# A gated delta-rule scan on one core: block outputs summed by the tensor engine, other work placed in other sub-blocks

**Trace summary.** The page is one execution under the profiler, slowest core; times in us unless marked ns, Lnnn a source line. Parts: engine busy times, 40 slices in busy tenths (PEclk is TensorE's granted clock), DMA queues, the critical chain, the costliest instruction groups (busy, mean ns, idle before and its releaser), DMA issues. The chain is left out here.

```text
span 8808.3 us, 87476 instructions
## 1 busy us (share of the span) xinstructions
PE 6480.5 (74%) x27344; PEld 4214.1 (48%) x27344; DVE 5165.6 (59%) x7070; ACT 2555.6 (29%) x4568; POOL 2223.1 (25%) x2410
## 2 busy tenths in 40 slices
PE   2888756666666666665988996854427989898799
PEld 1766534444444444443545882322216832222587
DVE  2888856666666666665655322378887743333322
ACT  1222222332323232332432211144421223333121
POOL 0555454554545454552110110100000000000011
PEclk6999877777777777777998997865555578888899
DMA  4333332222222222222121003211102211111200
GB/s 150 117 137 137 133 74 56 65 48 56 65 54 62 54 56 65 54 51 86 43 71 51 29 22 134 72 36 29 29 8 61 58 39 29 39 29 22 103 29 27
DMA packets 626830, 545.37 MB, mean 62 GB/s; under 512 B 460721, under 2 KB 537009, under 8 KB 593329
## 3 DMA queue, kind: packets, MB, share of 16 engines
q1 hardware_dynamic: 626528, 541.45, 21.8%
HBM read 380.02 MB, written 161.35 MB: 61 GB/s over the span
## 5 line engine op out<-in xcount | busy, mean ns | idle before, releaser
L885 POOL TENSOR_TENSOR ffn_hid_low<-ffn_hid,ffn_hid_high 128x512 fp32r<-128x512 f32 x128 | 164.6, 1286 | 3564.6 <-ACT ffn_hid_high L875 3564.6
L297 PE MATMUL proj_acc<-proj_xn,proj_w 128*128 128x512 f32 x3072 | 730.3, 401 | 124.6 <-ACT proj_decay L343 90.2
L2283 PE MATMUL attend_ot<-attend_e,attend_v 128*64 128x512 f32 (+3 forms) x1280 | 679.8, 621 | 93.2 <-ACT attend_e L2310 93.2
L297 PEld LDWEIGHTS proj_acc<-proj_xn,proj_w 128*128 128x128 f32 x3072 | 595.3, 194 | 259.7 <-ACT proj_decay L343 93.2
L390 DVE SCALAR_TENSOR_TENSOR proj_y<-proj_raw,proj_cw,proj_y 128x2048 f32<-128x2048 f32 x144 | 575.5, 3996 | 19.1 <-DVE proj_y L386 3.0
L1907 PE MATMUL csum_sc<-csum_qk 96*128 96x512 f32 (+3 forms) x640 | 289.1, 568 | 395.4 <-ACT csum_e L1931 350.0
L1369 PE MATMUL scan_tr_ps<-scan_idt,scan_U 128*128 128x128 f32 x384 | 154.2, 402 | 432.4 <-DVE scan_U L1559 432.3
L1284 PE MATMUL scan_bc_ps<-scan_stage,scan_ones 128*128 128x512 f32 x512 | 448.9, 976 | 11.8 <-POOL scan_stage L1461 9.4
L1461 POOL TENSOR_TENSOR scan_stage<-scan_X,scan_k 128x384 f32<-128x384 f32 (+3 forms) x448 | 438.1, 1014 | 11.1 <-ACT scan_k L1139 11.1
L938 DVE TENSOR_TENSOR ffn_hid<-ffn_gate,ffn_l 128x512 f32<-128x512 f32 x128 | 88.1, 688 | 582.5 <-PE ffn_l L821 351.8
L1951 DVE TENSOR_REDUCE csum_mx<-csum_sc 128x1 f32<-128x2048 f32 (+15 forms) x256 | 327.4, 1284 | 144.2 <-PE csum_sc L1910 144.1
(11 more groups left out here) (228 smaller groups left out, 15306.7 us busy)
## 6 DMA issues: line engine op xcount, KB each, us to landing
scan_abar<-decays SPq DMA_DIRECT2D x64, 1024.0 KB, 6.3
csum_qk<-qk SPq DMA_DIRECT2D x96, 256.0 KB
cmax_qk<-qk SPq DMA_DIRECT2D x96, 256.0 KB
attend_qk<-qk SPq DMA_DIRECT2D x96, 256.0 KB
proj_beta_rows<-beta SPq DMA_DIRECT2D x16, 1024.0 KB, 8.1
stream_k<-proj_res SPq DMA_DIRECT2D x16, 1024.0 KB, 3.9
stream_beta_k<-proj_resb SPq DMA_DIRECT2D x16, 1024.0 KB, 3.9
stream_beta_v<-proj_resb SPq DMA_DIRECT2D x16, 1024.0 KB, 3.8
```

The source lines that it names most:

```text
L297: mm = pe.matmul(acc[:, (j * TT + t) % 8, :], w[:, u, wh, j, k, :], xn[:, xh, k, t * TOK:(t + 1) * TOK], start=(p == 0 and k == 0), stop=( ...
L885: pool.tensor_tensor(hid_low[:, x % 2, :], hid[:, x % 2, :], hid_high[:, x % 2, :].bitcast(F32), ALU.subtract).then_inc(low_done, 1)
L2283: pe.matmul(ot[:, g % 2, lo:TOK], v[:, u, kt, :], e[:, x % RINGS, lo:TOK], start=(kt == 0), stop=(x == last_of[g])).then_inc(summed, 1)
```

**Old kernel.**

- median of 3 runs: 8813.1 us (8812.46 to 8828.77)
- profiled execution: 8810.11 us, of which the span from first to last instruction is 8808.3 us
- busy over the span: PE 6480.5 us, weight loads 4214.1, DVE 5165.6, ACT 2555.6, POOL 2223.1
- mean granted clock of PE: 0.789
- scan, correction reductions: 512, the first starting at 1153.3 us, the last at 4084.8 us

**Reference program.**

```python
def step(St, inp):
    kt, qt, vt, at, bt = inp
    Sk = jnp.einsum('bhij,bhj->bhi', St, kt)
    err = Sk - vt
    Sn = at[..., None] * St - (bt[..., None] * err)[..., None] * kt[:, :, None, :]
    ot = jnp.einsum('bhij,bhj->bhi', Sn, qt)
    return (Sn, ot)
_, outs = jax.lax.scan(step, S0, (tfirst(k), tfirst(q), tfirst(v), tfirst(a), beta.transpose(1, 0, 2)))
```

**Patch.** The reduction `out_sum` is gone from DVE. In its place PE multiplies the identity with the five products and lets PSUM add them, in the first 256 columns of `bc_ps`; the product from `z_ps` is double-buffered for that, and the products that are zero for later tokens are left out by narrowing the matmul. Both sums of a pair stand in the odd sub-block: that of the previous pair's odd sub-block at its start, that of the even one after `cross` 2. `bc_ps` is now shared among spreads, sums and key transposes, so their waits change: spread 3 of a pair moves into the even sub-block of the pair itself, spreads 0 and 1 of the next pair stay in the even one, spread 2 goes after `cross` 1 of the odd one. ACT's copies and POOL's scaling of `Pq` follow (`scale_pq`, three products that were in `prepare`), and the fourth fill of `stage_products` is made at the start of the even sub-block. The projection stands after `cross` 1 (even) or `cross` 0 (odd), the turn-back before the transposes of U in the odd one, and both Gram blocks ahead of `cross` 3. On DVE the even sub-block's output products move from before block 3 to before block 2, and the scaling of state quarters 0 and 1 to before blocks 2 and 3 of the odd sub-block.

The diff, cut to its core (DVE's and PE's order, the new functions, the queues that meet on `bc_ps`):

```diff
@@ def relay_a
                 reach(act, u_done, 8 * (q - 1))
+                reach(act, oq_step, NOQ * (q - 1))
@@ ACT body
                 if e == 0:
+                    if not is_first(p):
+                        spread(it, pu, 3)
                     if left >= 2:
                         relay_a(it, pu + 1)
...
-                    if not is_first(n):
-                        copy_o(it, u - 1)
                     turn_z(n + 1)
-                    evacuate(n, e, 3)
                     if left >= 2:
                         spread(it, pu + 1, 1)
+                    evacuate(n, e, 3)
                 else:
+                    if not is_first(p):
+                        copy_o(it, u - 2)
                     if left >= 4:
                         relay(it, pu + 2)
                     if left >= 1:
+                        turn_z(n + 1)
+                        turn_kt(p)
                         spread(it, pu + 1, 2)
+                        copy_g(it, pu + 1)
                     copy_o(it, u - 1)
                     if left >= 1:
-                        spread(it, pu + 1, 3)
-                        turn_kt(p)
-                        copy_g(it, pu + 1)
-                        turn_z(n + 1)
                         evacuate(n, e, 3)
@@ PE
+            def sum_outputs(n, z):
+
+                pe.wait_ge(op_done, n + 1)
+                pe.wait_ge(oz_done, n + 1)
+                pe.matmul(o_ps, idt[:, :], OP[:, SUB_T + z, :], start=True, stop=False)
+                for s in range(SUB_T):
+                    at = s * 4 * H
+                    mm = pe.matmul(o_ps[:, at:], idt[:, :], OP[:, s, at:], start=False, stop=s == SUB_T - 1)
+                mm.then_inc(o_summed, 1)
...
-                if e == 0 and not is_first(p):
-                    update_state(p, (0, 1))
+                if e == 0:
+                    if not is_first(p):
+                        update_state(p, (0, 1))
+                        spread(it, pu, 3)
+                elif not is_first(p):
+                    pe.wait_ge(bc_evac, 4 * (p + 1) + 2 if left >= 1 else 4 * p + 4)
+                    sum_outputs(n - 2, 1)
                 turn_u(n, e, c, 0)
...
+                    if left >= 2:
+                        spread(it, pu + 1, 0)
                 elif left >= 1:
-                    spread(it, pu + 1, 2)
+                    project_state(it, u + 1, range(4))
+                    turn_k(p, pu)
                 turn_u(n, e, c, 1)
...
                 cross(n, e, z, 1)
+                if e == 0:
+                    project_state(it, u + 1, range(4))
+                elif left >= 1:
+                    spread(it, pu + 1, 2)
                 if left >= 1:
                     gram_next(it, u, (2, 3))
+                turn_u(n, e, c, 2)
+                cross(n, e, z, 2)
                 if e == 0:
                     if left >= 2:
-                        spread(it, pu + 1, 0)
...
+                        spread(it, pu + 1, 1)
+                else:
+                    if left >= 1:
+                        pe.wait_ge(bc_evac, 4 * (p + 1) + 3)
+                    else:
+                        pe.wait_ge(o_copied, 2 * p)
+                    sum_outputs(n - 1, 0)
+                    if left >= 1:
+                        turn_back(it, u + 1)
                 if left >= 1:
-                    project_state(it, u + 1, (2, 3) if e == 0 else range(4))
                     turn_u(n, e, c, 3)
-                    if e == 0 and left >= 2:
-                        spread(it, pu + 1, 1)
-                    turn_back(it, u + 1)
+                    if e == 0:
+                        turn_back(it, u + 1)
                     gram_block(it, u + 1, 0)
+                    gram_block(it, u + 1, 1)
                     cross(n, e, z, 3)
-                    gram_block(it, u + 1, 1)
@@ POOL body
-                if u % 2 == 0 and left >= 2:
-                    prepare(it, u // 2 + 1)
-                if u % 2 == 1 and left >= 4:
-                    stage_products(it, u // 2 + 2)
+                pu = u // 2
+                if u % 2 == 0:
+                    if left >= 2:
+                        stage_products(it, pu + 1, (4,))
+                    if not is_first(it * PAIRS + pu):
+                        scale_pq(it, pu, 2)
+                    if left >= 2:
+                        prepare(it, pu + 1)
+                else:
+                    if left >= 1:
+                        scale_pq(it, pu + 1, 0)
+                    if left >= 4:
+                        stage_products(it, pu + 2, (1, 2, 3))
+                    if left >= 1:
+                        scale_pq(it, pu + 1, 1)
@@ DVE body
-                if not first and e == 1:
-                    out_products(c, 0, 1 - z)
-                    out_sum(n - 1, 1 - z)
+                if e == 1:
+                    out_products(n - 1, p, c, 0, 1 - z)
...
                     scale_u(late(c, 0, BLOCK_T), late(c, 0, BLOCK_T), d16[:, c, 1], first_scaled)
+                    if left >= 1:
+                        scale_state(p, 0)
+                elif not first:
+                    out_products(n - 1, p - 1, 1 - c, 1, 1 - z)
...
                     mask_next(n, e)
-                if not first and e == 0:
-                    out_products(1 - c, 1, 1 - z)
-                    out_sum(n - 1, 1 - z)
-                if e == 1 and left >= 1:
-                    scale_state(p, 0)
+                    if e == 1:
+                        scale_state(p, 1)
```

More of the change, by code:

```diff
@@ L1034, in scan_phase @@
         pre_step = sem("pre_step")
+        oq_step = sem("oq_step")
         g_copied = sem("g_copied")
@@ L1279, in spread @@
                 pe.wait_ge(staged, NSTAGE * q + (2, 4, 5, 7)[f])
-                if f == 0 and not (isinstance(q, int) and q < 2):
-                    pe.wait_ge(kt_evac, q - 1)
+                if f == 2 and not is_first(q):
+                    pe.wait_ge(kt_evac, q)
+                elif f == 3 and not is_first(q):
+                    pe.wait_ge(o_copied, 2 * q - 1)
                 else:
@@ L1477, in stage_products @@
                                            (8, 1, 0, 0, 3), (12, 1, 1, 1, 4), (15, 1, 3, 3, 4)):
+                    if fill not in fills:
+                        continue
                     n = SUB_T - t0
@@ L1495, in prepare @@
                 reach(pool, first_scaled, q - 1)
+                reach(pool, oq_step, NOQ * (q - 1))
                 mul(D[:, span(1, 0):span(1, 3)], D[:, span(0, 0):span(0, 3)], D[:, span(0, 1):span(0, 4)]).then_inc(pre_step, 1)
+                after(1)
+                mul(D[:, span(2, 0):span(2, 2)], D[:, span(1, 0):span(1, 2)], D[:, span(0, 2):span(0, 4)]).then_inc(pre_step, 1)
+                after(2)
+                mul(D[:, span(3, 0)], D[:, span(2, 0)], D[:, span(0, 3)]).then_inc(pre_step, 1)
@@ new lines, in prepare @@
+                after(3)
+                whole = D[:, span(3, 0)].rearrange("p (e a two) h -> p e a two h", e=2, two=2)
+                mul(d8[:, c], whole[:, :, :, 0], whole[:, :, :, 1]).then_inc(pre_step, 1)
+                after(4)
+                mul(d16[:, c], d8[:, c, :, 0], d8[:, c, :, 1]).then_inc(pre_step, 1)
+                after(5)
+                mul(d32[:, c], d16[:, c, 0], d16[:, c, 1]).then_inc(pre_step, 1)
+                pool.wait_ge(bc_evac, 4 * q + 1)
+                mul(K[:, 1:3], K[:, 1:3], D[:, span(0, 1):span(2, 1):5]).then_inc(pre_step, 1)
@@ L1504, in prepare @@
                 mul(tmp[:, 0:2], K[:, 3:6:2], K[:, 0:4:3]).then_inc(pre_step, 1)
-                after(5)
-                whole = D[:, span(3, 0)].rearrange("p (e a two) h -> p e a two h", e=2, two=2)
-                mul(d8[:, c], whole[:, :, :, 0], whole[:, :, :, 1]).then_inc(pre_step, 1)
+                after(7)
                 mul(tmp[:, 2], K[:, 5], K[:, 1]).then_inc(pre_step, 1)
-                after(8)
+                after(10)
                 add(K[:, 1:5:3], K[:, 1:5:3], tmp[:, 0:2]).then_inc(pre_step, 1)
-                after(7)
@@ L1526, in prepare, with scale_pq @@
                 mul(wt[:, 5], K[:, 5], v[:, 2]).then_inc(pre_step, 1)
[L1527 removed]
+                after(17)
                 add(w[:, 1:4], wt[:, 0:3], v[:, 1:4]).then_inc(pre_step, 1)
[L1529 to L1530 removed]
+                after(20)
+                add(w[:, 2:4], w[:, 2:4], wt[:, 3:5]).then_inc(pre_step, 1)
                 after(21)
[L1532 to L1534 removed]
                 add(w[:, 3], w[:, 3], wt[:, 5]).then_inc(pre_step, 1)
+            def scale_pq(it, pu, step):
+                it, pu = pair_of(it, pu)
+                q, c = it * PAIRS + pu, pu % 2
+                D = pr[:, c]
+                pool.wait_ge(bc_evac, 4 * q + 2 + step)
+                if step == 0:
+                    out, by = Pq[:, c, 2, 3], D[:, span(0, 3)]
+                elif step == 1:
+                    out, by = Pq[:, c, 0, 1:4], D[:, span(0, 1):span(2, 1) + 1:5]
+                else:
```

(7 more changed lines are left out.)

73 lines of the change are left out of this document (28 added, 45 removed).

**Outcome.** The edit saved 2.9% of the run time.

The changed kernel takes **8555.4 us**, the median of 4 runs (8540.6 to 8586.7), against 8812.8 (8809.3 to 8828.8) for the kernel before beside it: ratio 0.9709, interval 0.9679 to 0.9739, so 257 us less. The forecast was 8430, the range 8280 to 8690; the measured time stands at the upper end of the forecast's own part of that range, 8280 to 8554, about a microsecond beyond it. The profiled execution took 8560.45 us, 8558.6 of it span.

What follows compares the result with a forecast made beforehand. A PE-DVE chain in the scan bounds the kernel, 45.9 us a pair. Odd 17.9, even 19.6, branch 0.5 make 38.0, with clock mix 39.9; saving 6.0 x 64 = 384 gives 8430 us, range 8280 to 8690.

Steps and rivals of the forecast that it cites:

- the forecast's own part of that range: Whole kernel: 8280 to 8554 us, from 37.5 us a pair to 41.9 with half the path at each clock level.
- The sums were on the chain: Scan, DVE: output sums of 2.42 us (odd) and 2.31 (even) delay the next link; forecast chance 0.78.
- The chain in the new order: Scan sub-blocks walked link by link at the high clock level: odd 17.9 us, even 19.6 us.
- The loss by the copies: Even sub-block: DVE's scalings wait for ACT's late state copies; block 1 at +6.6 instead of +3.9, a loss of 2.7 us.
- The loop branch: Scan loop, once in four pairs: block 0 waits 1.70 us for nothing shown, adding about 0.5 us a pair.
- The scalings in the even sub-block: DVE's scalings of state quarters 2 and 3, 0.65 us each, waiting for ACT's state copies.
- POOL in DVE's way: Rival, odd sub-block: five DVE operations each wait out a POOL staging instruction; 43.6 us a pair, 8666 us; chance 0.13.
- The low level's price of the narrow pieces: PE's narrow matmuls take 1.3 times as long at the low clock level (1.38 / 1.06).
- the first sum: Odd sub-block start, PE: 896 columns priced at 2.1 us, between 1.86 and 3.34.
- The clock: PE: three quarters of the path at the high level, giving 39.9 us a pair; a clock above 0.8 as sign.
- The even sum hidden: Rival: the turn-back wait grows as block 3 comes earlier, even sub-block stays 24.4 us; 8685 us; chance 0.05.
- PE as the bound: Rival: PE's own work, all at the low clock level, takes 46.7 us a pair; 8864 us, slower; chance 0.04.

Runs made afterwards that it cites:

- which the run leaves beside POOL: Changed kernel with ACT's copies of state quarters 0 and 1 put ahead of spread 3's copies and the decay relay: 8387.7 us, ratio 0.9511.
- the run with all three edits: Changed kernel with scan loop written out, two state copies ahead of spread 3's, POOL held until even sub-block state scalings are done: 8268.5 us.

**Why the prediction was right, and where it was short.**

*The sums were on the chain*: right, and shown by their removal in the old order, 4.9 us a pair against 2.42 + 2.31.

*The chain in the new order*: right in kind. The wait for the late state copies (1.95 us, 2.5 expected), the shorter wait for the turn-back, the clock above 0.8 and sums near the two prices all came. The loss by the copies was priced at 2.7 us and measured at 2.6, in part by luck: the scalings behind them, which the run leaves beside POOL, were priced at half of what they took.

*Size*: 42.0 us a pair instead of 39.9, so 257 us saved instead of 384. Three terms were sized too small. **The loop branch**, taken as 0.5 us a pair from DVE's wait of 1.70 before, is 1.7: the row was one of a kernel without sums on PE, in which the branch cost less, so this is a price of the sums that the forecast did not have; up to 77 us. **The scalings in the even sub-block**, 0.65 each from rows of a place where POOL rested, took 1.36 there: the rival's mechanism (POOL in DVE's way) came, but in the sub-block that the forecast had charged nothing for it; keeping POOL away gives 84. **The low level's price of the narrow pieces**, 1.3 times the high one by the row of 1.38, is 1.8 times: that row stood in a stretch that held both levels (0.79 from 2413 to 2415), while the same piece of the kernel before takes 1.91 wholly at the low one (0.50 from 2506 to 2509):

```profile
2506.83 1.91 PE L1315 MATMUL scan_z_ps<-scan_idt,scan_zT 128*128 128x128 f32 x8
```

With 1.8 the forecast's low-level path gets some 5.5 us longer, a quarter of which is 1.4 us a pair (an estimate). Together the three are more than the 125 us missing. Others went the other way: the first sum took 1.74 and not 2.1, and the state copies let the scalings begin at +4.5 and not +5.1. Losses overlap too, as the run with all three edits shows.

*The clock* itself was taken well: three quarters of the path at the high level would be a mean of 0.875, the stretch has 0.86. So the upper end of the own range, meant for a path half at the low level, was reached for other reasons. The forecast expected PE to stand 2.7 us in the even sub-block; it stood 4.09, with the low level behind it.

*The rivals.* POOL in DVE's way: in part. Its price was 236 us; holding POOL back in the even sub-block gives 84. In the odd one, where the rival put it, no run takes POOL away alone, but the two state scalings there took 1.63 and 1.37 us, charged at 1.0 and 1.1, together 0.9 us a pair more than charged. In the run with the sums on DVE, where POOL happened to rest at both moments (2419.37 and 2423.89), they took 0.74 and 0.68. The even sum hidden: no, by the old order without its sum. PE as the bound: no, PE is busy 737 of 1000 at 0.86. The new order alone would have been slower than before, but the forecast had no case for that, since it never split the change.

**What to carry to other kernels.**

In a chain that two engines hand to and fro, an operation is worth its length on the engine where the chain waits for it; moving it pays even when the other engine takes as long, provided that engine would have stood idle there. When a step is moved, price it by rows taken beside the same neighbours (a POOL instruction reading SBUF doubled a scaling), and look for every small queue that it now stands behind: two state copies, one branch and POOL's staging were worth as much as the change itself. Try the parts of a combined change apart: here the rearrangement alone loses 100 us, the sums' removal alone gains 314, and three small edits behind them gain 287 more. And see where in a loop turn a difference stands before explaining it by the place that was edited: two experiments on the sums showed mostly the branch.

**What the runs showed that was not expected.**

A loop branch has no fixed price: 3.1 us a turn in the old kernel, 7.3 (109 / 15) in the changed one, with the same number of turns, and PE's stop at it goes from 1.7 to 5.6 us with the sums that PE makes elsewhere in the turn. Added PE work can cost less than its length: away from the branch, 3.76 us of matmuls were worth 0.7 us a pair in the change, and both sums nothing that shows beside DVE's, where the pieces behind the second one ran at the high level (cross 3 in 1.05 us instead of 1.92). And in the new order the clock follows DVE's stops: with DVE's sums it was 0.74 to 0.77, with or without PE's, and 0.83 to 0.86 without them. In the old order it stayed at 0.76 without any sum; what keeps it down there no run shows.
